# Perceiver block on eight cores: staggered projection units in four banks, context also loaded turned

### What does this kernel compute?

```python
def reference(x, ctx_4096, ...):
    # x (64, 32, 512), ctx (64, 257, 512), float32
    x = x + xattn(layernorm(x), ctx)   # one head, keys = ctx Wk', values = ctx itself
    x = x + attn(layernorm(x))         # 32 query heads, 8 key/value heads of 128, rope, causal;
                                       # int4 weights, a scale for each 128 inputs and column
    x = x + ffn(layernorm(x))          # 512 -> 1376 -> 512, silu gate, fp6 inputs, fp4 weights
    return x

def _dequant_matmul(x, qw, scales):
    w = (qw.astype(jnp.float32) - ZERO) * jnp.repeat(scales, GS, axis=0)   # ZERO 8, GS 128
    return x @ w
```

### What does the change do?

The context is passed in a second, turned form and loaded straight into `THT`; transposes, copies and the separate last key column go. Wq and Wk are kept in the slots of weight pieces 4 to 7 until these are loaded. Units are staggered: in step s, quarter s - u of each of up to four units u runs, in banks 0, 1, 2 and 7. The turned values use bank 3, one of the score banks. Chunks 2 and 3 are loaded behind pieces 0 and 1, ScalarE takes their sizes just before the projections, and VectorE takes all zero points. The VectorE work of chunk pair 1 moves behind the start of the projections.

```diff
-        THT = [a.take([QB, KC, KEYS + 1]), Space(region, ths, a.at).take([QB, KC, KEYS + 1])]
+        WqT, Wk = (WR[:, k:k + 2].rearrange("p s c -> p (s c)").bitcast(F32).rearrange("p (k d) -> p k d", k=KC)
+                   for k in (SLOTS - 4, SLOTS - 2))
+        THT = a.take([B, KC, KEYS])
...
-        BANKS = 3
+        PROJECT_BANK = (0, 1, 2, 7)
+        BANKS = len(PROJECT_BANK)
...
-        V_BANK = 1 % BANKS
+        V_BANK = 3
...
-        SCORES_ROUND = (13, 13)
-        CONTEXT_ROUND = ((19, 19), (21, 21))
-        HIGH_ROUND = (20, 22)
+        PAIR_STEPS = UNITS // PAIRS
+        TURN_V_STEP, SCORES_STEP, TURN_KEY_STEP = 8, 10, 7
+        SOFTMAX_1_STEP, EXP_STEP, SOFTMAX_2_STEP = 12, 13, 14
+        CONTEXT_STEP, HIGH_STEP, LOW_STEP = (16, 19), (17, 20), (18, 21)
...
-        FF_SIZE_GROUP = {0: (4, 5), 2: (6, 7), 4: (8,), 5: (9,)}
+        FF_SIZE_STEP = {0: 4, 1: 5, 5: 6, 7: 7, 15: 8, 19: 9}
+        FF_SCALE_STEP, FF_FLOOR_STEP, FF_ROUND_STEP = {3: 2, 11: 3, 23: 4}, {0: 1, 4: 2, 13: 3}, {1: 1, 5: 2, 16: 3}
+        FF_CAP_STEP, FF_LAST_STEP = {2: 1, 6: 2, 17: 3}, {2: 1, 7: 2, 17: 3}
...
+            def load_keys(b):
+                sp.dma_start(THT[:, b], ctx_t[b]).then_inc(keys_in[b // QB], 16)
...
+            sp.dma_start(WqT, wq_t.rearrange("(k p) d -> p k d", p=P)).then_inc(wq_in, 16)
             load_ff(0)
-            sp.dma_start(WqT, wq_t.rearrange("(k p) d -> p k d", p=P)).then_inc(wq_in, 16)
...
+            for b in range(B):
+                load_keys(b)
             sp.dma_start(SQ[:], s_qkv).then_inc(scales_in, 16)
             sp.dma_start(SO[:], s_o).then_inc(scales_in, 16)
+            sp.dma_start(CL[0:B], ctx[:, KH * P, :]).then_inc(last_in, 16)
+            for b in range(B):
+                load_ctx(b)
+            sp.wait_ge(piece_in[1], 16)
+            load_ff(2)
+            load_ff(3)
...
-            for grp in range(GROUPS):
-                p, half = divmod(grp, 2)
-                for g in range(KC):
-                    for u in units(grp):
-                        project(u, g)
+            for s in range(STEPS):
+                for u in units(s):
+                    project(u, s - u)
+                for pair in range(PAIRS):
+                    since = s - PAIR_STEPS * pair
+                    if since == TURN_V_STEP:
+                        turn_v(pair)
+                    if since == SCORES_STEP:
                         for q in range(NT):
+                            scores(pair, [q])
...
             residual_x(0)
             ln_apply(2, 0, x1n_ready)
-            ff_rounded(1)
+            zero_point(0)
             residual_x(1)
+            zero_point(1)
             x1_low(0)
             ln_apply(3, 1, x1n_ready)
             x1_low(1)
+            zero_point(2)
+            ff_scales(1)
+            zero_point(3)
             zero_point(4)
...
-            for b in range(2, 6):
-                tht_copy(b)
             exp_x(0)
-            tht_copy(6)
-            tht_copy(7)
             p_turned(0)
-            zero_point(0)
             exp_x(1)
-            zero_point(1)
             p_turned(1)
-            zero_point(2)
             x1_high(0)
-            zero_point(3)
             x1_high(1)
+            ff_sizes(2)
+            ff_sizes(3)
...
-            po.wait_ge(ff_in[0], 32)
+            po.wait_ge(ctx_in[5], 16)
             load_piece(0)
             load_piece(1)
+            root(2)
+            po.wait_ge(piece_in[1], 16)
             load_piece(2)
             load_piece(3)
```

More of the change, by code:

```diff
@@ L88, in const_table, with build @@
     return np.concatenate([np.cos(freqs), np.sin(freqs), -np.sin(freqs), causal, *own, np.full((P, 1), -0.5), np.eye(P)], 1).astype(np.float32)
-def build(nc, x, ctx, last_keys_t, wq_t, bq, wk, bk, pieces, s_qkv, s_o, ff, consts, out):
+def build(nc, x, ctx, ctx_t, wq_t, bq, wk, bk, pieces, s_qkv, s_o, ff, consts, out):
     B = ctx.shape[0]
@@ L177, in build @@
         CN = a.take([B, KH, D])
-        CL, LT = a.take([D]), a.take([KC, B])
+        CL = a.take([D])
         PR = a.take([NT, KEYS + 1])
@@ L214, in build @@
             ln_step ln_root xn_ready xt_done xt_ready qt_done qt_ready qp_done qp_ready qb_done qb_ready
-            tr_done tht_ready last_put sx_done sx_step sx_exp ptr_done pt_ready pown_ready av_done x1_ready
+            sx_done sx_step sx_exp ptr_done pt_ready pown_ready av_done x1_ready
             x1n_ready l2_tr l2_hi l2_lo ratio_step ratios_ready
@@ L222, in build @@
          ln_step, ln_root, xn_ready, xt_done, xt_ready, qt_done, qt_ready, qp_done, qp_ready, qb_done, qb_ready,
-         tr_done, tht_ready, last_put, sx_done, sx_step, sx_exp, ptr_done, pt_ready, pown_ready, av_done, x1_ready,
+         sx_done, sx_step, sx_exp, ptr_done, pt_ready, pown_ready, av_done, x1_ready,
          x1n_ready, l2_tr, l2_hi, l2_lo, ratio_step, ratios_ready,
@@ L229, in build @@
         ctx_in = [sem(f"ctx_in{b}") for b in range(B)]
+        keys_in = [sem(f"keys_in{T}") for T in range(NT)]
         piece_in = [sem(f"piece_in{k}") for k in range(SLOTS)]
@@ L241, in build, with units @@
         ot_even, ot_ready = sem("ot_even"), sem("ot_ready")
-        GROUPS = UNITS // BANKS
-        def units(grp):
-            return range(BANKS * grp, BANKS * grp + BANKS)
+        STEPS = UNITS + KC - 1
+        def units(s):
+            return range(max(s - KC + 1, 0), min(s + 1, UNITS))
         def kind(u):
@@ L288, in context_bank @@
             return ps[:, C_BANK[j % len(C_BANK)]].rearrange("p (r q i) -> p r q i", r=2 * REP, q=NT)
-        PAIR_ROUNDS = 2 * KC
-        SCORES_ROUND = (13, 13)
-        CONTEXT_ROUND = ((19, 19), (21, 21))
-        HIGH_ROUND = (20, 22)
+        PAIR_STEPS = UNITS // PAIRS
+        TURN_V_STEP, SCORES_STEP, TURN_KEY_STEP = 8, 10, 7
+        SOFTMAX_1_STEP, EXP_STEP, SOFTMAX_2_STEP = 12, 13, 14
+        CONTEXT_STEP, HIGH_STEP, LOW_STEP = (16, 19), (17, 20), (18, 21)
         SCORES_HEAD = {4: 3}
         CONTEXT_HEAD = {3: (2, 0), 6: (2, 1), 11: (3, 0), 17: (3, 1)}
-        SOFTMAX_1_HEAD, EXP_HEAD, SOFTMAX_2_HEAD = {5: 3}, {0: 2, 7: 3}, {1: 2, 8: 3}
-        POINT_GROUP = {0: (5,), 1: (6,), 2: (7, 8), 3: (9,), 4: (10,), 5: (11,), 6: (12, 13), 7: (14,)}
-        LOAD_GROUP = {1: (8,), 2: (9, 10), 3: (11,), 4: (12,), 5: (13,), 6: (14, 15), 7: (16, 17)}
+        SOFTMAX_1_HEAD, EXP_HEAD, SOFTMAX_2_HEAD = {5: 3}, {7: 3}, {8: 3}
+        POINT_STEP = {6: 5, 8: 6, 10: 7, 12: 8, 14: 9, 16: 10, 18: 11, 21: 12, 23: 13, 25: 14}
+        LOAD_UNIT = {2: 6, 4: 7, **{2 * i - 10: i for i in range(SLOTS, 17)}, 23: 17}
         POINT_HEAD = {2: 15, 7: 16, 14: 17, 18: 18, 23: 19}
-        FF_SIZE_GROUP = {0: (4, 5), 2: (6, 7), 4: (8,), 5: (9,)}
-        FF_SCALE_GROUP, FF_FLOOR_GROUP, FF_ROUND_GROUP = {0: 2, 2: 3, 6: 4}, {1: 2, 3: 3}, {1: 2, 4: 3}
-        FF_CAP_GROUP, FF_LAST_GROUP = {0: 1, 2: 2, 5: 3}, {0: 1, 2: 2, 5: 3}
+        FF_SIZE_STEP = {0: 4, 1: 5, 5: 6, 7: 7, 15: 8, 19: 9}
+        FF_SCALE_STEP, FF_FLOOR_STEP, FF_ROUND_STEP = {3: 2, 11: 3, 23: 4}, {0: 1, 4: 2, 13: 3}, {1: 1, 5: 2, 16: 3}
+        FF_CAP_STEP, FF_LAST_STEP = {2: 1, 6: 2, 17: 3}, {2: 1, 7: 2, 17: 3}
         FF_SIZE_HEAD = {7: 10, 9: 11}
@@ L358, in load_ctx @@
                 sp.dma_start(CN[:, b], ctx[b, 0:KH * P, :].rearrange("(h p) d -> p h d", p=P)).then_inc(ctx_in[b], 16)
+            def load_keys(b):
+                sp.dma_start(THT[:, b], ctx_t[b]).then_inc(keys_in[b // QB], 16)
             sp.dma_start(X[:], x.rearrange("(t p) d -> p t d", p=P)).then_inc(x_in, 16)
             sp.dma_start(CT[:], consts).then_inc(consts_in, 16)
+            sp.dma_start(WqT, wq_t.rearrange("(k p) d -> p k d", p=P)).then_inc(wq_in, 16)
             load_ff(0)
-            sp.dma_start(WqT, wq_t.rearrange("(k p) d -> p k d", p=P)).then_inc(wq_in, 16)
             sp.dma_start(bqS, bq).then_inc(bias_in, 16)
             sp.dma_start(bkS, bk).then_inc(bias_in, 16)
-            sp.dma_start(LT, last_keys_t).then_inc(last_in, 16)
-            sp.dma_start(CL[0:B], ctx[:, KH * P, :]).then_inc(last_in, 16)
+            sp.dma_start(Wk, wk.rearrange("(k p) d -> p k d", p=P)).then_inc(wk_in, 16)
             load_ff(1)
[L368 to L376, removed]
+            for b in range(B):
+                load_keys(b)
             sp.dma_start(SQ[:], s_qkv).then_inc(scales_in, 16)
             sp.dma_start(SO[:], s_o).then_inc(scales_in, 16)
+            sp.dma_start(CL[0:B], ctx[:, KH * P, :]).then_inc(last_in, 16)
[4 more added lines that the diff above has]
+            load_ff(3)
             for c in range(FF_SLOTS, NFF):
@@ L409, in _ @@
                 mm.then_inc(qt_done, 1)
[L410 to L419, removed]
             pe.wait_ge(wk_in, 16)
@@ L437, in scores_x @@
             def scores_x(T):
-                pe.wait_ge(tht_ready, QB * T + QB)
-                pe.wait_ge(last_put, T + 1)
+                pe.wait_ge(keys_in[T], 16 * QB)
                 pe.wait_ge(qp_ready, KC)
@@ L443, in scores_x @@
```

(149 more changed lines are left out.)

29 lines of the change are left out of this document (removed).

### What did one profiled run look like?

One profiled execution on the slowest core, in us unless ns is written; L12 is line 12 of the kernel. 1 busy time (PEld: TensorE's weight loads), 2 busy tenths in 40 slices (PEclk: granted clock), 3 DMA queues, 4 the chain that ended last, 5 costly groups with the idle time before them and its releaser, 6 DMA issues.

```text
span 256.2 us, 4340 instructions; the slowest of 8 cores (251.2 to 256.2 us)
## 1 busy us (share of the span) xinstructions
PE 193.0 (75%) x1670; PEld 124.8 (49%) x1670; DVE 194.9 (76%) x325; ACT 166.5 (65%) x373; POOL 25.2 (10%) x40
## 2 busy tenths in 40 slices
PE   0398999884777977987797949739967868719954
PEld 0276897321543534834573528527835546503422
DVE  1329734979708999899669990999795999787993
ACT  2322465673599999799979870962699968701431
POOL 0200003013000010000001010100000000001770
PEclk9999888865578886888888885775899999956999
DMA  6999995978981398522732662170599401400002
GB/s 164 278 316 326 328 326 112 150 127 166 241 147 22 63 216 171 87 43 54 219 79 43 124 117 52 25 139 3 107 194 190 76 3 32 82 3 0 0 0 82
DMA packets 26579, 31.41 MB, mean 123 GB/s; under 512 B 18488, under 2 KB 18872, under 8 KB 26560
## 3 DMA queue, kind: packets, MB, share of 16 engines
q1 hardware_dynamic: 23680, 20.66, 31.0%
q0 software_dynamic: 2880, 10.49, 24.3%
HBM read 36.78 MB, written 0.52 MB: 146 GB/s over the span
## 4 chain that ended last, share of the span: by engine, by line
PE 32%; DVE 31%; ACT 21%; issue 8%; DMA 4%; POOL 1%; SPq 1%; POOLq 1%; DVEq 0%; ACTq 0%
ACT ps L1079 9%; PE ps L492 5%; PE ps L514 5%; DMA region<-wq_t 4%; PE ps L566 4%; PE ps L407 4%; PE ps L426 3%; PE ps L528 3%; ACT region L1094 3%; DVE region L828 3%; DVE region L870 3%; PE ps L599 2%; DVE FI L705 2%; ACT ps L1143 2%; ACT FT L1012 2%
## 5 line engine op out<-in xcount | busy, mean ns | idle before, releaser
L492 PE MATMUL ps<-lnT,WR 128*128 128x256 f16 x384 | 65.5, 319 | 12.0 <-ACT ps L1079 4.9
L1079 ACT ACTIVATE ps<-ps,RQ 128x256 f32<-128x256 f32 x144 | 56.5, 575 | 15.3 <-PE ps L492 15.1
L492 PEld LDWEIGHTS ps<-lnT,WR 128*128 128x128 f16 x384 | 37.1, 110 | 39.3 <-ACT ps L1079 19.3
L566 PE MATMUL ps<-region,WR 128*128 128x256 f16 x256 | 34.2, 280 | 9.9 <-DVE ps L909 4.1
L1143 ACT ACTIVATE ps<-ps,RO 128x256 f32<-128x256 f32 x90 | 35.0, 571 | 7.4 <-PE ps L566 7.1
L566 PEld LDWEIGHTS ps<-region,WR 128*128 128x128 f16 x256 | 23.4, 99 | 20.1 <-issue 15.3
L1193 POOL DMA_DIRECT2D WR<-pieces x20 | 11.2, 563 | 126.2 <-PE ps L492 94.3
L1012 ACT ACTIVATE FT<-FA 128x1408 bf16<-128x1408 bf16 x12 | 17.9, 1494 | 4.3 <-DMA FA<-ff 4.3
L828 DVE TENSOR_TENSOR region<-region,CT 128x512 f32<-128x512 f32 x32 | 19.9, 684 | 0.0
L1094 ACT ACTIVATE region<-ps,SQ 128x256 f32<-128x256 f32 x48 | 19.8, 668 | 0.0
L665 DVE TENSOR_SCALAR FM<-FT 128x2816 uint16<-128x2816 uint16 x6 | 5.3, 889 | 18.4 <-ACT FT L1012 18.4
(11 more groups left out here) (112 smaller groups left out, 298.0 us busy)
## 6 DMA issues: line engine op xcount, KB each, us to landing
WR<-pieces POOLq DMA_DIRECT2D x20, 512.0 KB, 7.3
FA<-ff SPq DMA_DIRECT2D x12, 704.0 KB, 11.4
region<-ctx SPq DMA_DIRECT2D x8, 512.0 KB, 15.7
region<-wq_t SPq DMA_DIRECT2D x1, 1024.0 KB, 10.8
region<-wk SPq DMA_DIRECT2D x1, 1024.0 KB, 13.7
X<-x SPq DMA_DIRECT2D x1, 512.0 KB, 4.4
out<-region SPq DMA_DIRECT2D x2, 256.0 KB, 2.1
region<-FM SPq DMA_TRANSPOSE x12, 4.0
```

The lines of the kernel that those rows point to most:

```text
L492: mm = pe.matmul(ps[:, b, m * TOK:(m + 1) * TOK], w, lnT[:, z, g], start=(g == 0 and m == 0 and z == 0), stop=(z == 1), skip_group_check=True)
L566: mm = pe.matmul(ps[:, bank, n % 2 * TOK:(n % 2 + 1) * TOK], w, CX[:, z, h], start=(h < 2 and n % 2 == 0 and z == 0), stop=(z == 1), skip_ ...
L1079: ins = act.activation(at, at, ACT.Identity, scale=RQ[:, g, 2 * u + m:2 * u + m + 1])
```

### How long did it take before?

| what | us |
|---|---|
| median of 3 runs | 257.24 (256.54 to 257.45) |
| profiled execution, its own time | 257.95 |
| span of its slowest core | 256.2 |
| PE busy | 193.0 (75%) |
| VectorE (DVE) busy | 194.9 (76%) |
| ScalarE (ACT) busy | 166.5 (65%) |
| GpSimd (POOL) busy | 25.2 (10%) |
| chain of waits | PE 32%, DVE 31%, ACT 21%, issue 8%, DMA 4% |
| DMA | 31.41 MB, mean 123 GB/s |

### What did the forecast say?

Context transfers, transposes and copies were taken to bound the front, VectorE the stretch from projections to last head. 257 - 8 (front) + 2 (late sizes) - 6 (loop) = 245 us, range 238 to 253.

### Faster or slower?

Slower: a run takes 1.9% more time than it did.

The changed kernel takes 261.88 us (median, 261.54 to 262.75) against 257.35 us (256.54 to 257.56) for the kernel before, run beside it: a ratio of 1.0187, 95% interval 1.0154 to 1.022. It is slower, where 245 us was forecast. Some executions of any kernel here are slower as a whole, with a lower clock on one half of the cores; the ratios leave these out.

A forecast was written before the change was run, and what follows sets the result against it.

The forecast's parts named there:

- Context landing near 47 us, first projection near 58: Front: some 13.8 MB at 310 GB/s land near 47 us; second attend and 7 us more follow; 8 us gained.
- Transposes and copies as what the front waits for: Before the first projection at 66.4 us: sixty-four TensorE transposes and eight ScalarE copies of 1.03 us stand in the wait chain.
- ScalarE's sizes of chunks 2 and 3 may take 2 or 3 back: Ahead of ScalarE's first scaling: these sizes, fed late, may cost 2 or 3 us of the 8 us gained.
- Staggering fills VectorE's holes of 10 to 15 us: Loop: score, softmax and context work overlap four projection banks, filling most of VectorE's 10 to 15 us idle; net gain 6 us.
- VectorE's 12 us more in the loop: Loop: VectorE inherits one chunk pair's scales, floor and rounding (about 10 us) and four zero points of 0.7 us.
- The way to the other side: Extra transfers delay projections to 66 us or later, VectorE's extra 12 us only half hidden: 263 us; slower given 0.08.

### Why was the prediction wrong?

Two stretches are told apart here: the front, up to the first projection matmul, and the loop, from there to the start of the last one. Their times are means of the eight cores. Chunks are the loads of feed-forward weights (704 KB each, SyncE's queue), pieces those of the attention weights (512 KB each, GpSimd's queue).

**The main cause.** The change adds 4.2 MB of turned context to a front whose DMA engines were full until 40 us already, and the chunks and weight pieces that the projections start with are held back behind it. Leaving out 3.6 of these 4.2 MB, with every instruction of the compute engines kept, took the kernel from 261.9 to 251.6 us, and the loop from 107.0 to 97.5. In the changed kernel the first pieces are issued at 43.9 us and chunks 2 to 5 from 54.6 us on; with the bytes left out, at 30.4 and 41.1. So every engine in the changed kernel idles between 60 and 80 us: on its slowest core ScalarE waits 9.9 us for feed-forward chunks, VectorE 11.3 us for pieces, piece 4 takes 19.36 us from issue to landing, and TensorE waits 11.8 us for ScalarE's scaling. The time that VectorE loses there isn't given back, since it works 9.5 us or more of every 10 for the next 70 us. TensorE's clock doesn't explain the loss: a projection matmul takes 309 ns in the mean, before the change 319.

**Context landing near 47 us, first projection near 58: the times nearly right, the path wrong.** The projections began at 57.8 to 61.4 us on the eight cores (before: 63.0 to 66.9), a mean of 59.3, and on the slowest core nothing is left in SyncE's queue from 46 to 54.6 us. But it is not the transfers that the front waits for. The forecast let the second attend, the matmuls that weigh the context, start when the context and two pieces have landed. It starts at 52.0 us, behind a chain that runs through chunk 1's transfer (it ends at 19.5 us), VectorE's work on chunk pair 0 and on the ratios of scales (20.95 to 38.9 us), and then softmax and attend of both halves of the tokens in turn. Leaving out 3.6 MB did not bring the first projection forward (59.6 us). That 58 came so near is in part luck, since what it was added up from is not what the front waits for. The two pieces, counted at 310 GB/s like the rest, had landed only at about 54.8 us. For the context itself the rate was read a little low: from 20 to 30 us the kernel before moved 332 GB/s, which hardly changes the sum.

**Transposes and copies as what the front waits for: mostly wrong.** The kernel that kept them on TensorE and ScalarE, but had the staggered loop and the change's placement of vector work, began its projections at 61.2 us; with the staggered loop alone it was 66.0, and in the changed kernel 59.3. So moving the vector work shortened the front by 4.8 us, and the turned load with its new order of transfers by 2. No run separates the removed transposes from that order.

**"ScalarE's sizes of chunks 2 and 3 may take 2 or 3 back": the term that failed.** The direction was right and the term several times too small: the late transfers cost about 10 us (251.6 against 261.9), nearly all of it in the loop. Only the transfers up to the first projection were added up, some 13.8 MB, and for what comes right behind them, four chunks (2.9 MB) and pieces 2 to 5 (2.1 MB), no account was made. Nor does the rate of 310 GB/s hold for them: with chunks and pieces in flight together the full DMA engines moved 198 to 217 GB/s, so 5.0 MB take 23 to 25 us, an estimate from these rows, and they were issued from 54.6 us on. From the first projection matmul to the last of the output heads, 4 us less were forecast in sum (6 gained, 2 given back), and 7.6 more were measured (153.7 to 161.3 us).

**Staggering fills VectorE's holes of 10 to 15 us: right in kind, by half in size, in the kernel as changed.** Between 80 and 180 us VectorE's idle time went from 12.5 us (core 1 before) to 6.7 (core 6 after). With the staggered loop alone put into the kernel before, it took 250.2 us against 258.9 us beside it, a ratio of 0.9673, and the loop went from 96.6 to 90.7 us. Three more microseconds came in the output heads behind it (57.1 to 54.1 us).

**VectorE's 12 us more in the loop: wrong as a cost.** Moving the scales, floor and rounding of pair 1 and four zero points in this way, with no transfer added, left the ratio where it was (0.9684 and 0.9673). The moved work left the front, which became 4.8 us shorter (66.0 to 61.2 us), and the loop grew by 3.9 (90.7 to 94.6). Here work that moved along a busy engine changed place, and the sum stayed.

**The way to the other side was half right.** "The extra transfers slow everything beside them, ScalarE waits for chunks 2 and 3" was named with 263 us, and 261.9 us was measured. The cause it named is the one found, but two of its terms did not come: the projections started earlier, at 59 us and not at 66 or later, and stalled after their first quarter; and VectorE's 12 us added nothing by themselves. So the near figure is in part luck. A slower kernel was given a chance of 0.08, although the rows that spoke for it (DMA share 0.89 to 0.99 up to 40 us) were the ones the sum was made from.

**The gates are a part.** With the waits on the loads of chunks 2 to 5 and pieces 2 to 5 removed, the changed kernel took 256.8 us, a ratio of 0.9935 to the kernel before. The loop was 96.6 us again, but the first projection went to 65.7 us, because pieces 0 and 1 came late and their zero points stand inside VectorE's chain of the layer norm. Putting chunks 2 and 3 ahead of the context instead, with their vector work, gained nothing clear: a ratio of 1.0128 (1.0049 to 1.0208), beside 1.0187 for the changed kernel. The shares don't add up. By the ratios to the kernel before run beside each, taking the gates off is worth 2.5% of its time, leaving out 3.6 MB 4.0%, and both together 5.0% (251.2 us).

**What stays open.** With the turning kept on TensorE and the same vector work the loop took 94.6 us, with seven eighths of the turned context left out 97.5 us. These 3 us may lie in the later issue of pieces 6 and 7 or in the order of the chunks. No run separates the two. Whether the change would pay with its first pieces issued ahead of the context wasn't tried either.

### What carries over to other kernels?

A second, turned load in place of on-chip transposes is paid for by whatever queues behind it: here it took at most 2 us off the front and cost about 10 behind it. Add up the bytes beyond the first use too, up to where the next loads are needed, and at the rate that each queue's loads reach. An instruction that waits for a transfer blocks all behind it in its engine's order (ScalarE's first scaling stood behind 3.5 us of waiting for chunk 3), so work that is off the path, such as quantising later weights, should not stand ahead of the first use of the path unless its data is surely there. When a change bundles a loop and a front, time each alone: here the loop alone gave 8.7 us, and the turned load with its order and gates took some 13 away (ratios of 0.9684 without it and 1.0187 with it, both with the same loop and vector work).

### What did the runs show of the hardware?

Bytes of the two queues do not cost the same time of the DMA engines. The lines give packets, MB and the share of the 16 engines' time. In this order: the kernel after, core 6, 10 to 40 us (context and other loads of SyncE's queue, q1); the same core, 60 to 80 us (pieces on GpSimd's queue, q0, beside chunks on q1); the staggered loop with the vector work moved, core 5, 40 to 60 us (pieces with next to nothing beside them); the kernel after, 175 to 230 us (the DMA transposes of the feed-forward weights).

```profile
q1 hardware_dynamic: 4018, 9.48, 97.1%
...
q0 software_dynamic: 581, 2.14, 66.7%
q1 hardware_dynamic: 401, 1.99, 35.2%
...
q0 software_dynamic: 843, 3.11, 101.2%
...
q1 hardware_dynamic: 17280, 4.33, 46.6%
```

So the context loads reach 325 GB/s of engine time, chunks beside pieces 283, pieces beside chunks 160, and pieces by themselves 154. Pieces are slow whether or not something runs beside them, and that, more than the mixing, is why the full engines moved only 198 to 217 GB/s between 60 and 80 us. The size of the packets doesn't explain it: those of the pieces (3.7 KB in the mean) are larger than those of the context (2.4 KB). What does isn't shown. Over the whole kernel after, q0 took 23.2% of 260.0 us for 10.49 MB, 60.3 us or 174 GB/s, and q1 34.7% for 24.85 MB, 90.2 us or 275 GB/s; q1's figure is held down by the DMA transposes, 4.33 MB at 169 GB/s. The kernel before shows the same: 24.3% of 256.2 us for 10.49 MB is 168 GB/s, and 31.0% for 20.66 MB is 260 GB/s.

A piece that takes 6.4 us from issue to landing in the median took 19.36 us when issued beside the chunks at 58.6 us; the median chunk took 7.2 us over the whole kernel and 13.2 us between 40 and 80 us. The Trainium skill says in "DMA: Bandwidth & Descriptors", section "SWDGE vs HWDGE vs iDMA", that the loads of GpSimd and of the sync engine feed different queues inside each DMA engine, which serves them in turn. The trace agrees as far as it goes: between 60 and 80 us 2.14 MB of pieces and 1.99 MB of chunks moved side by side, and neither waited for the other to finish.

The loss is larger on the slowest core than in the mean. In the profiled executions the mean span of the eight cores went from 254.1 to 255.6 us, and the slowest from 256.2 to 260.0. The spread of the cores was 6.5 to 10.3 us in the four executions of the kernel after, and 3.1 to 8.8 us in 24 of the kernel before: a tendency, as the ranges overlap.
